# Fillers between two attentions replaced by work from later places

**Trace summary.** How to read it: one execution, slowest core, us unless ns; L and a number is a source line. 1 busy time by engine, 2 the same in 40 slices (tenths; PEclk the granted TensorE clock), 3 DMA queues, 4 the chain that set the end, 5 groups by cost and what they waited for, 6 DMA issues and landing times.

```text
span 356.5 us, 7361 instructions
## 1 busy us (share of the span) xinstructions
PE 330.9 (93%) x2792; PEld 214.7 (60%) x2792; DVE 213.3 (60%) x401; ACT 172.0 (48%) x296; POOL 131.9 (37%) x162
## 2 busy tenths in 40 slices
PE   8989888899999999897999999999998989998966
PEld 4555444455566897454566666766654767665644
DVE  1979578784233342779544474564597566548864
ACT  3246456667864014425555556445754327364113
POOL 7711302020202002224555567545462665686020
PEclk9999899999999999999999999999999999999999
DMA  5896200002010000001000102001010021002000
GB/s 163 346 425 231 65 17 1 2 2 61 17 43 3 0 2 1 3 14 45 2 2 4 59 4 61 3 1 62 24 40 2 4 59 32 1 3 82 10 7 22
DMA packets 14114, 17.13 MB, mean 48 GB/s; under 512 B 3841, under 2 KB 12417, under 8 KB 13441
## 3 DMA queue, kind: packets, MB, share of 16 engines
q1 hardware_dynamic: 14080, 16.67, 13.7%
HBM read 15.50 MB, written 1.11 MB: 47 GB/s over the span
## 4 chain that ended last, share of the span: by engine, by line
PE 77%; DVE 18%; issue 3%; POOL 1%; ACT 0%; DVEq 0%; POOLq 0%
PE psum L656 74%; DVE nm L1499 4%; DVE neg_max L1574 4%; DVE rden L1520 1%; PE psum L680 1%; DVE rden L1601 1%; DVE stats L1389 1%; DVE xn L1401 1%; DVE cw_sum L1435 1%; POOL rstd L1253 1%; DVE late_sb L1624 1%; PE psum L963 1%; DVE r_q L1432 1%; PE psum L737 1%; DVE late_sb L1627 0%
## 5 line engine op out<-in xcount | busy, mean ns | idle before, releaser
L1574 DVE TENSOR_REDUCE neg_max<-psum 128x2 f32<-128x768 f32 x64 | 60.1, 956 | 43.0 <-PE psum L656 42.9
L1159 ACT ACTIVATE r_p<-psum 128x1536 f32<-128x1536 f32 x32 | 46.4, 1451 | 44.4 <-PE psum L656 44.3
L656 PE MATMUL psum<-r_q,r_ko 64*128 64x256 f32 x384 | 53.6, 376 | 0.0
L656 PE MATMUL psum<-r_p,r_v 128*32 128x256 f32 (+1 forms) x512 | 52.0, 397 | 0.0
L1252 POOL TENSOR_SCALAR veps<-mv 128x2 f32<-128x2 f32 x16 | 3.7, 229 | 130.1 <-DVE mv L1392 130.1
L1499 DVE TENSOR_REDUCE nm<-psum 128x2 f32<-128x512 f32 x64 | 39.6, 685 | 8.2 <-PE psum L656 8.1
L656 PEld LDWEIGHTS psum<-r_q,r_ko 64*128 64x128 f32 x384 | 42.4, 187 | 2.5
L1354 POOL TENSOR_TENSOR late_sb<-r_p 128x512 f32<-128x512 f32 x21 | 27.3, 1299 | 42.6 <-ACT r_p L1159 34.4
L1093 ACT ACTIVATE r_p<-psum 128x1024 f32<-128x1024 f32 x32 | 31.0, 1021 | 17.1 <-PE psum L656 17.1
L656 PEld LDWEIGHTS psum<-r_p,r_v 128*32 128x32 f32 (+1 forms) x512 | 23.0, 125 | 23.4 <-issue 12.0
L656 PE MATMUL psum<-nmt,r_w 64*128 64x512 bf16 (+1 forms) x128 | 32.8, 323 | 0.0
(11 more groups left out here) (164 smaller groups left out, 552.9 us busy)
## 6 DMA issues: line engine op xcount, KB each, us to landing
r_q<-in_tw SPq DMA_DIRECT2D x4, 1024.0 KB, 15.8
r_q<-inverse_rows SPq DMA_DIRECT2D x24, 128.0 KB, 3.0
late_sb<-in_late SPq DMA_DIRECT2D x1, 1484.0 KB, 10.5
r_ko<-in_mem_k SPq DMA_DIRECT2D x4, 256.0 KB, 4.0
rows_sb<-in_rows SPq DMA_DIRECT2D x1, 836.0 KB, 7.0
r_w<-in_wv SPq DMA_DIRECT2D x1, 512.0 KB, 11.3
r_w<-in_wk SPq DMA_DIRECT2D x1, 512.0 KB, 15.2
r_w<-in_wq SPq DMA_DIRECT2D x1, 512.0 KB, 19.7
```

Of the source, the lines that this page charges most:

```text
L656: return nc.tensor.matmul(o, w, m, start=start, stop=stop, skip_group_check=True)
L1159: nc.scalar.activation(p1[:, n % 2], scores1, ACT.Exp, scale=float(DK1) ** -0.5).then_inc(sem("s1_read_a"), 1)
L1574: signal(nc.vector.tensor_reduce(neg_max1[:, b % 2, qt, :, c], psum[:, o:o + 2, 0:keys], AX.X, ALU.max, negate=True), kind)
```

**Old kernel.**

| what | value |
|---|---|
| median of 3 executions | 357.48 us (357.05 to 358.5) |
| the profiled execution's own time | 358.58 us |
| its span | 356.5 us |
| TensorE busy | 330.9 us (93%) |
| VectorE busy | 213.3 us (60%) |
| ScalarE busy | 172.0 us (48%) |
| GpSimd busy | 131.9 us (37%) |
| share of the chain that ended last | PE 77%, DVE 18%, issue 3%, POOL 1% |
| 112 to 124 us: PE, DVE, ACT busy | 11.84, 4.59, 1.07 us |
| 124 to 136 us | 12.00, 4.37, 3.35 us |
| 136 to 147 us | 9.03, 5.47, 4.76 us |
| 147 to 158 us | 10.10, 8.45, 3.28 us |
| 158 to 172 us | 11.48, 11.71, 7.35 us |

**Computes.**

```python
x = x + L0_xattn(layernorm(x), ctx, ctx)   # 16 heads of 8
x = x + L0_ffn(layernorm(x))               # per batch: weights merged from 8 experts by a gate
x = x + L1_xattn(layernorm(x), ctx, ctx)   # 16 heads of 64, 128 memory keys and values more
x = x + L1_ffn(layernorm(x))               # routed experts and a convolution

# L0_ffn
h = relu(einsum('bsh,oh->bso', x, gate_w1) + gate_b1)
g = (einsum('bso,eo->bse', h, gate_w2) + gate_b2).mean(axis=1)
mW1 = W1 + einsum('be,efh->bfh', g, TW1)   # first merge  (units m1)
mW2 = W2 + einsum('be,ehf->bhf', g, TW2)   # second merge (units m2)
u = gelu(einsum('bsh,bfh->bsf', x, mW1) + mb1[:, None, :])       # up products   (u1)
out = einsum('bsf,bhf->bsh', u, mW2) + mb2[:, None, :]           # down products (y1)
```

**Patch.** Two calls of `warm(2)` go, one in front of the transposes `xt1` of the last batch, one between the first merge and the first up products: four fillers, eight matmul instructions in the trace. `v1` (3, 0) and (3, 1) stand in the first place, `m2` (0) in the second; `k1` (1, 4) and (1, 5) stand where `v1` (3, 0) was, and `u1` of batch 3 where `v1` (3, 1) was. All of these units come from later places in the list, where they are no more.

```diff
     step("norm", (1, B - 1))
     small("k1", (1, 0), "a", wide)
-    warm(2)
+    for j in range(2):
+        small("v1", (3, j), "a", wide)
     small("xt1", (B - 1,), "a", wide)
     for c in range(1, 3):
         small("k1", (1, c), "a", wide)
     small("g1", (B - 1,), "a", wide)
     small("k1", (1, 3), "a", wide)
     small("gc", (), "v", wide)
-    small("v1", (3, 0), "a", wide)
+    for c in range(4, 6):
+        small("k1", (1, c), "a", wide)
     small("mb", (), "v", wide)
 
 
     for k in range(4):
         small("m1", (k,), "v", wide)
-    warm(2)
+    small("m2", (0,), "v", wide)
...
     u1(0)
-    for k in range(4):
+    for k in range(1, 4):
         small("m2", (k,), "v", wide)
     u1(1)
     small("y1", (0,), "v", wide)
     u1(2)
     step("norm", (2, 0))
-    small("v1", (3, 1), "a", wide)
+    u1(3)
     small("xt2", (0,), "a", wide)
     small("y1", (1,), "v", wide)
     small("q1", (0, 0), "a", wide)
     step("norm", (2, 1))
     small("q1", (0, 1), "a", wide)
     beside = [
-        [("u1", (3, 0), "a")],
-        [("u1", (3, 1), "a"), ("xt2", (1,), "a")],
+        [],
+        [("xt2", (1,), "a")],
         [("y1", (2,), "v")],
-        [("norm", (2, 2), ""), ("k1", (1, 4), "a")],
+        [("norm", (2, 2), "")],
         [("xt2", (2,), "a"), ("y1", (3,), "v")],
-        [("norm", (2, 3), ""), ("k1", (1, 5), "a"), ("k1", (1, 6), "a")],
+        [("norm", (2, 3), ""), ("k1", (1, 6), "a")],
         [("xt2", (3,), "a"), ("k1", (1, 7), "a")],
         [],
     ]
```

**Forecast.** The prediction took TensorE to set the pace around the change, with an unbroken chain of waits of 23.95 us. Its terms 0.3 - 1.8 + 0.3 - 0.9 = -2.1 us led to 355.5 us, range 354.3 to 357.0.

**Outcome.** Slower: a run takes 0.74% more time than it did.

In alternating executions of both kernels the changed kernel took 360.84 us (median of 12; 358.79 to 367.18), the kernel before 358.3 us (median of 12; 356.59 to 361.48). The ratio is 1.0074, 95% interval 1.0053 to 1.0095: about 2.6 us slower. Medians here are of all executions; executions that fell in a disturbed state are left out of every ratio. The forecast of 355.5 us started from 357.48 us, the median of three executions; the twelve here put the kernel before at 358.3 us, so 0.8 us of the distance to the forecast lie in its starting point.

The account below looks back on a forecast made before the run.

Parts of the forecast that it names:

- the one on the two key tiles: Later places of the second attention's row maxima: taking two key tiles out saves nothing, since VectorE is nearly always busy there.
- the 0.9 us that the row maxima were to gain: Second attention's row maxima: the half up product of 1.13 us goes, VectorE's 0.90 us idle ends, 0.9 us gained.
- a slowdown of over 0.5%: Whole kernel: slower by over 0.5%, chance 0.04; within 0.5% had 0.39, faster by over 0.5% had 0.57.
- The filler in front of the transposes was free: First filler pair costs nothing; value tiles there delay the gate 0.2 us, two key tiles add about 0.1 us.
- The filler between the merges lay on the chain: Second filler pair, 1.94 us on the chain: a quarter of the second merge bridges the wait, saving about 1.8 us.
- The moved up product delays the transposes: Behind the first down product: 0.9 us more work against 0.66 us of idle TensorE, transposes about 0.3 us later.
- TensorE is dense behind the maxima: From the row maxima to the end: the summed gain of 2.1 us is carried through, as TensorE is dense.
- The way to no gain that the forecast named: ScalarE's eight evictions moved forward delay gate and transposed tile over a microsecond each, maxima lose bank lead; ends at 358.2 us.

**Why the prediction was wrong.**

The main cause of the 2.6 us is the order of two PSUM banks, and the step of the forecast that failed first is the one on the two key tiles: it put them at nothing, as taking them out of the row maxima saves nothing there, and left it at that. But the banks are handed out in a ring, and a small unit taken out can move the ring for all that follow. By the list of units one key tile does it alone: the first two score tiles of batch 1 changed places between banks (0, 1) and (6, 7), and the third, always in (0, 1), had to wait for both their maxima. TensorE idled 1.73 us instead of 0.60 us, and in the profiled execution its clock fell to half within that idle time. Put alone on the kernel before, this order of banks took 360.2 us, a ratio of 1.0059 [1.003, 1.0088]; taken out of the changed kernel alone, it left 357.83 us, a ratio of 1.0003 [0.9973, 1.0033]. Of the 2.68 us lost at this place, 1.36 us are the wait (5.56 us against 4.20 us from the last packed maxima to the first exponential, in the trace with the banks alone and the clock full), and the remaining 1.32 us are put down to the half clock; the matmuls that ran at it there took 1.28 us more than at full clock (0.50, 1.24 and 1.29 us against 0.35, 0.71 and 0.69 us).

The second failed step is the 0.9 us that the row maxima were to gain: up to VectorE's reading of the third down product they lost 0.56 us, as TensorE idled where the up product had been and then ran at half clock. The forecast gave a slowdown of over 0.5% a chance of 0.04.

Point by point:

- *The filler in front of the transposes was free, and the tiles in its place would cost the gate 0.3 us.* Right in kind, too large: from these transposes to the first merge 0.07 us were lost.
- *The filler between the merges lay on the chain, and a part of the second merge bridges the same wait: -1.8 us.* Right in the trace: from the first merge to the first down product the changed kernel is 1.71 us faster. This edit alone on the kernel before shortened the same stretch by the same 1.71 us, but in time it was not shown by itself: it took 357.76 us, ratio 0.9994 [0.997, 1.0018], and six of its 11 executions had a lower mean clock than the usual one before.
- *The moved up product delays the transposes behind the first down product by 0.3 us.* 0.04 us were measured: the 16 matmuls of both up products took 3.62 us, 0.71 us more than the up product and the value tile before (1.89 and 1.02 us), and the 0.66 us of idle time took up nearly all of that.
- *Without the up product in the row maxima VectorE loses its 0.90 us of idle time, so 0.9 us are gained.* The idle time went, and the third down product started 0.83 us earlier. Then more than that was lost: TensorE had idled 1.56 us in the wait for a bank that the up product used to fill, and 3 us later it ran the down product at half clock. From the start of the down product to VectorE's reading of it 3.93 us passed, against 2.54 us before, so that the stretch as a whole lost 0.56 us. With one filler back at each of the two places (banks swapped back) the idle time was 0.51 us, the clock stayed at 1.00, the stretch gained 0.41 us (12.64 us from the transposes `xt2` to that reading, 13.05 us before), and the kernel took 356.58 us, ratio 0.9951 [0.9922, 0.998], against 1.0003 with the banks alone. The two intervals just overlap, so the trace shows this part better than the times do. Even at full clock the 0.9 us were thus sized too high, as far as a run with fillers in these places can show it.
- *TensorE is dense behind the maxima, so what is gained arrives at the end.* Right up to 341 us: a shift of -1.30 us at 168.57 us was still -1.33 us at 341.20 us. Then half clock near the end cost 1.55 us in this execution. The idle 2.76 us in front of it stands in the trace before as well, where the clock did not fall.
- *The way to no gain that the forecast named: ScalarE's evictions, moved forward, delay the gate and the transposed tile by over a microsecond each, and the maxima lose their lead in banks.* The banks did cost time, but at another place and by another route, the order in the ring. The late evictions did not come: between 104 and 170 us TensorE's one wait for ScalarE was 0.3 us long, 0.2 us before.

What the forecast left out altogether is TensorE's clock. It read the granted 1.00 of every stretch as given. Yet removing work from a stretch whose pace VectorE sets does not only free TensorE: it makes idle time longer, and in the trace of the changed kernel the clock fell to 0.50 at both of the idle stretches that the change made (1.56 and 1.73 us). Over the eight profiled executions half clock at about 144 us stands in the two with the idle 1.56 us and in none of the six without; half clock at 164 to 170 us stands in two of the three with the idle 1.73 us and in none of the five without. The Trainium skill, in "TensorE: Matmul & The Clock Gate", section "What's actually happening", tells of a monitor that sets the clock, at one of two levels, by how busy the array has lately been. By the same section of the Trainium skill this monitor works to times of its own, which do not start with the kernel. If so, the same idle stretch need not be followed by half clock every time. The traces agree: with the banks alone swapped on the kernel before, the 1.73 us of idle time stood at a clock of 1.00, in the changed kernel the clock fell to 0.50 in them.

What stays open: why moving the second merge alone, and putting the up products back without any filler (banks swapped back), ended nearer to no change (0.9994 and 0.9976) than the 1.7 us shorter chain says. Both profiled executions fell to half clock at about 340 us, where that of the kernel before did not, and both had more executions at 0.990 (6 of 11 and 4 of 11, against 2 of 33 and 3 of 21 of the kernel before beside them). Five of the eight profiled executions fell there, all without the filler between the merges. The three that did not are the kernel before, the same with the banks alone swapped, and the changed kernel with banks swapped back and two fillers in the row maxima, which reached this place earliest of all (338.51 us). So an earlier arrival alone is not always followed by the fall; what decides it was not isolated.

How the bank order's loss divides into wait and clock rests on single traces. Sorted by mean clock the times do not confirm it: the two executions of the changed kernel at 0.986 took 358.79 and 359.05 us, no more than the six at 0.986 with the banks swapped back (median 359.10 us). What the swap back changed most clearly in the times is how often the clock fell: nine of the changed kernel's 12 executions stood at 0.981 and one at 0.967, none of these 11 under 0.986.

**What to carry to other kernels.**

Where buffers are handed out in a ring, print the assignment of both versions beside the order of the work: taking out one small unit can swap the banks of tiles far behind it, and here that cost 0.59% of the whole time by itself. Before work is moved out of a stretch in which TensorE waits for another engine, ask how long the wait becomes without it; here idle stretches that grew from 0.5 and 0.6 us to 1.56 and 1.73 us were followed by half clock. Replace fillers one place at a time, and put a filler back where TensorE turns up idle: two of them, with the banks swapped back, took the kernel from 357.83 to 356.58 us (ratios 1.0003 and 0.9951 to the kernel before, with intervals that just overlap).

**What the runs showed of the hardware.**

- The granted clock had two levels in these traces, 1.00 and 0.50. In the changed kernel one stretch at 0.50 began a little after 144 us, when an idle time of 1.56 us had ended at 141.52 us; another began between 164 and 165 us, within an idle time of 1.73 us that ended at 165.21 us. The work behind the gap ran at half clock in both cases. Eight matmuls of a down product took 2.08 us in place of 1.16 us, four of the scores 1.24 us in place of 0.71 us.
- The same program came with several mean clocks: the kernel before with 1.000 in 5 of 33 executions (median 356.58 us), 0.995 in 25 (358.18 us) and 0.990 in 2 (360.23 us). One step of 0.005 thus went with 1.6 to 2.1 us. A difference of 0.5% between two kernels is of the size of one such step, and single executions can't settle it.
- An idle time of 2.76 us near the end was followed by half clock in some profiled executions (in the changed kernel the wait ended at 341.20 us and the clock was 0.53 from 342 to 343 us) and not in others (in the kernel before the same wait ended at 342.53 us and the clock stayed at 1.00).
